# Gated attention on one static plan for both images, with the weight squares split between ScalarE and VectorE

### Which function is being tuned?

```python
xn = x / jnp.maximum(norm, EPS) * g
uv = jax.nn.silu(jnp.einsum('bnd,de->bne', xn, W_uv) + b_uv)
u, v, base = uv[..., :H], uv[..., H:2 * H], uv[..., 2 * H:]
q = base * gamma[0] + beta[0]
k = base * gamma[1] + beta[1]
qk = jnp.einsum('bns,bms->bnm', q, k) * jax.lax.rsqrt(jnp.float32(S))
attn = jnp.square(jax.nn.relu(qk))
gated = u * jnp.einsum('bnm,bmh->bnh', attn, v)
return jnp.einsum('bnh,hd->bnd', gated, W_o) + b_o
```

### What was edited?

One table, made when the program is built, lists for every pair of both images which pair's scores are made ahead and which further jobs each engine does there. The loops of the engines are unrolled along it. The projections run in two PSUM banks of their own, between the pairs; those of the second image are placed among the first image's blocks. The base is projected twice, once for the keys and once, block by block, for the query. The bias of the values enters as a matmul with a row of ones. GpSimd splits the rows instead of VectorE. ScalarE's Square writes the rounded weights directly to their own buffer, which has three slots instead of four, and VectorE squares the Relu's result again, in float32, and subtracts the rounded weights from that. In the cut below the engines' unchanged matmuls of scores and weighing are left out.

```diff
+PAIRS = BT // 2
+AHEAD = 3
+ALL_PAIRS = BATCH * CHUNKS * PAIRS
+def pair_of(g):
+    block, p = divmod(g, PAIRS)
+    return *divmod(block, CHUNKS), p
+def gated_plan():
+    last = BATCH * CHUNKS
+    jobs = [[] for _ in range(ALL_PAIRS + 1)]
+    opening = [(None, [], [("split", 0), ("split", 1), ("rows", 0), ("base", 0), ("query", 0), ("rows", 1), ("value", 0),
+                           ("split", 2), ("base", 1), ("rows", 2)]),
+               (None, [0, 1], [("value", 1), ("base", 2), ("split", 3)]),
+               (None, [2], [])]
+    for i in range(CHUNKS - 3):
+        jobs[2 * i].append(("rows", i + 3))
+        jobs[2 * i + 1].append(("base", i + 3))
+        if i + 4 < CHUNKS:
+            jobs[2 * i].append(("split", i + 4))
+    for c in range(2, CHUNKS):
+        jobs[2 * c - 3].append(("value", c))
+    jobs[6].append(("add", 0))
+    for c in range(CHUNKS):
+        first = c * PAIRS
+        at = 6 if c else PAIRS - 3
+        jobs[first + at - 2].append(("split", CHUNKS + c))
+        jobs[first + at].append(("rows", CHUNKS + c))
+        jobs[first + at + 2].append(("base", CHUNKS + c))
+        jobs[(CHUNKS - 1) * PAIRS + 2 * c + 3].append(("value", CHUNKS + c))
+    jobs[(CHUNKS - 1) * PAIRS + 1].append(("add", 1))
+    for n in range(last):
+        jobs[n * PAIRS + 4].append(("gate", n))
+        if n:
+            jobs[n * PAIRS - 8].append(("query", n))
+            jobs[n * PAIRS + 3].append(("stats", n - 1))
+    jobs[ALL_PAIRS].append(("stats", last - 1))
+    ticks = [(g if g < ALL_PAIRS else None, [g + AHEAD] if g + AHEAD < ALL_PAIRS else [], jobs[g])
+             for g in range(ALL_PAIRS + 1)]
+    return opening + ticks
...
-    SLOTS = 4
-    LASTQ = CHUNKS - 1
+    PLAN = gated_plan()
+    SLOTS = 3
+    BLOCKS_ALL = BATCH * CHUNKS
+    TURNS = [job for _, _, jobs in PLAN for job in jobs if job[0] in ("rows", "base", "query", "gate", "value")]
+    TURN = {job: i for i, job in enumerate(TURNS)}
+    TAKEN = [sum((other[0] == "rows") == (job[0] == "rows") for other in TURNS[:i + 1]) for i, job in enumerate(TURNS)]
+    ORDER = {kind: {job[1]: i for i, job in enumerate(j for _, _, jobs in PLAN for j in jobs if j[0] == kind)}
+             for kind in ("split", "base", "value")}
...
-        pair = m.sb("pair", [P, CT, 2 * C])
+        pair = m.sb("pair", [P, 2, CT, 2 * C])
+        xT = m.sb("xT", [P, CHUNKS, CH], F32R)
-        xT = attn_hi[:, 0, 0:CH]
-        base, vb = attn[:, 0, 0:CH], attn[:, 0, CH:2 * CH].rearrange("p (t c) -> p t c", c=GH)
-        q, k = attn[:, 1, 0:CH], attn[:, 1, CH:2 * CH]
-        vs = gated[:].rearrange("p (t c) -> p t c", c=GH)
-        pBase, pU, pV, pT = pS[:, 0, :], pS[:, 1, :], pS[:, 2, :], pS[:, 3, :]
+        pX = m.ps("pX", [P, 2, 512])
...
         @block.tensor
...
+            def project(kind, n, col):
+                turn_free((kind, n))
+                wait_taken(pe, TURN["rows", n])
+                pe.wait_ge(split_done, 1)
+                for w in (whi, wlo):
+                    last = pe.matmul(bank((kind, n)), w[:, col:col + GH], xT[:, n % CHUNKS, :], start=w is whi, stop=w is wlo)
+                last.then_inc(turn_ready, 1)
...
+                out = bank(("value", n))
+                pe.matmul(out.rearrange("p (t c) -> p t c", c=GH), ones[:], bcast(bvrow[:], 1, CT), start=True, stop=False,
+                          skip_group_check=True)
+                for t in range(CT):
                     for w in (whi, wlo):
+                        last = pe.matmul(out[:, t * P:(t + 1) * P], xT[:, n % CHUNKS, t * P:(t + 1) * P], w[:, GH:2 * GH],
+                                         start=False, stop=t == CT - 1 and w is wlo, skip_group_check=True)
+                last.then_inc(turn_ready, 1)
...
+            for now, ahead, jobs in PLAN:
+                opens = now is not None and now and now % PAIRS == 0
+                if now is None or opens:
+                    for g in ahead:
+                        scores(g)
+                if now is not None:
+                    weigh_values(now)
+                    if opens:
+                        project_out(now // PAIRS - 1)
+                    else:
+                        for g in ahead:
+                            scores(g)
+                elif jobs and jobs[0][0] == "stats":
+                    project_out(BLOCKS_ALL - 1)
+                for kind, n in jobs:
+                    if kind == "rows":
+                        turn_rows(n)
+                    elif kind in ("base", "query"):
+                        project(kind, n, 2 * GH)
+                    elif kind == "gate":
+                        project(kind, n, 0)
+                    elif kind == "value":
+                        project_values(n)
...
         @block.scalar
...
+            def take_query(n):
+                wait_ready(act, ("query", n))
+                if n:
+                    act.wait_ge(qlo_made, n)
+                act.activation(q[:], bank(("query", n)), ACT.Silu, bias=bcol[:, 2:3]).then_inc(taken_by_act, 1)
+                act.wait_ge(q_made, n + 1)
+                if n >= 2:
+                    act.wait_ge(scores_ready, (n - 1) * PAIRS)
+                act.activation(qhi[:, n % 2, :], q[:], ACT.Copy).then_inc(qhi_made, 1)
...
-                        act.activation(attn[:, slot % 2, :], banks, ACT.Relu).then_inc(relu_made, 1)
-                        gated_wait(relu_made, g + 3)
-                        act.activation(attn[:, slot % 2, :], attn[:, slot % 2, :], ACT.Square).then_inc(squared, 1)
+            def relu_square(g):
+                act.wait_ge(scores_ready, g + 1)
+                if g >= 2:
+                    act.wait_ge(lo_made, g - 1)
+                banks = pS[:, 2 * (g % 2):2 * (g % 2) + 2, :].rearrange("p j q -> p (j q)")
+                act.activation(attn[:, g % 2, :], banks, ACT.Relu).then_inc(relu_made, 1)
+                act.wait_ge(relu_made, g + 1)
+                if g >= SLOTS:
+                    act.wait_ge(pairs_summed, g - SLOTS + 1)
+                act.activation(attn_hi[:, g % SLOTS, :], attn[:, g % 2, :], ACT.Square).then_inc(hi_made, 1)
...
         @block.gpsimd
...
+            def split(n):
+                i = ORDER["split"][n]
+                if i:
+                    pool.wait_ge(pair_made, i)
+                pool.tensor_tensor(xn[:], XC[:, tiles_of(n), :], bcast(scale[:, tiles_of(n)], 2, C), ALU.mult).then_inc(xn_made, 1)
+                if i >= 2:
+                    wait_ready(pool, ("rows", n - 2))
+                pool.wait_ge(xn_made, i + 1)
+                pool.tensor_copy(pair[:, n % 2, :, 0:C].bitcast(F32R), xn[:]).then_inc(xhi_made, 1)
+                pool.wait_ge(xhi_made, i + 1)
+                pool.tensor_tensor(pair[:, n % 2, :, C:2 * C], xn[:], pair[:, n % 2, :, 0:C],
+                                   ALU.subtract).then_inc(pair_made, 1)
...
         @block.vector
...
-                def remainder(qb, p, between=lambda: None):
-                    g = (n0 + qb) * PAIRS + p
-                    gated_wait(squared, g + 1)
-                    gated_wait(pairs_summed, g + 1)
-                    dve.tensor_copy(attn_hi[:, p % SLOTS, :], attn[:, p % 2, :]).then_inc(hi_made, 1)
-                    between()
-                    gated_wait(pairs_summed, g + (1 + SLOTS - 2))
-                    gated_wait(hi_made, g + 1)
-                    dve.tensor_tensor(attn_lo[:, p % 2, :], attn[:, p % 2, :], attn_hi[:, p % SLOTS, :].bitcast(F32),
-                                      ALU.subtract).then_inc(lo_made, 1)
+            def take_rows(n):
+                wait_ready(dve, ("rows", n))
+                if n >= CHUNKS:
+                    for kind in ("value", "query", "gate"):
+                        wait_ready(dve, (kind, n - CHUNKS))
+                dve.tensor_copy(xT[:, n % CHUNKS, :], bank(("rows", n))).then_inc(taken_by_dve, 1)
...
+            def make_query(n):
+                own = q[:]
+                wait_taken(dve, TURN["query", n])
+                dve.tensor_scalar(own, own, gb[:, 0:1], gb[:, 2:3], ALU.mult, ALU.add).then_inc(q_made, 1)
+                dve.wait_ge(qhi_made, n + 1)
+                dve.tensor_tensor(qlo[:, n % 2, :], own, qhi[:, n % 2, :].bitcast(F32), ALU.subtract).then_inc(qlo_made, 1)
+            def value_rest(n):
+                c = n % CHUNKS
+                own = slice(c * CT, (c + 1) * CT)
+                dve.wait_ge(vhi_made, ORDER["value"][n] + 1)
+                dve.tensor_tensor(Vlo[:, own, :], vs[:], Vhi[:, own, :].bitcast(F32), ALU.subtract).then_inc(vlo_made, 1)
+            def remainder(g):
+                dve.wait_ge(hi_made, g + 1)
+                dve.tensor_tensor(attn[:, g % 2, :], attn[:, g % 2, :], attn[:, g % 2, :], ALU.mult).then_inc(squared, 1)
+                if g and g % PAIRS == 0:
+                    gate(g // PAIRS - 1)
+                if g >= 2:
+                    dve.wait_ge(pairs_summed, g - 1)
```

(225 more changed lines are left out.)

177 lines of the change are left out of this document (21 added, 156 removed).

### Where does the old version spend its time?

The page is one execution under the profiler, slowest core; times in us unless marked ns, Lnnn a source line. Parts: engine busy times, 40 slices in busy tenths (PEclk is TensorE's granted clock), DMA queues, the critical chain, the costliest instruction groups (busy, mean ns, idle before and its releaser), DMA issues. The chain is left out here.

```text
span 2298.4 us, 34531 instructions
## 1 busy us (share of the span) xinstructions
PE 2051.2 (89%) x10692; PEld 1188.0 (52%) x10692; DVE 1566.7 (68%) x1968; ACT 1391.8 (61%) x2106; POOL 637.7 (28%) x789
## 2 busy tenths in 40 slices
PE   5479999987999999388999999999999998589998
PEld 2368888875888887233333333232233333456655
DVE  4667777766777776578787788776766652676665
ACT  4357777755777776134656666767777676234443
POOL 3222342244222422513222220000000000057775
PEclk9579999987999999589999999999999999589999
DMA  3000000000000000100000000000000000277774
GB/s 85 0 1 0 0 0 0 0 0 0 0 0 0 0 0 0 34 22 11 15 8 15 18 8 9 1 8 8 1 8 8 8 15 1 68 166 180 175 168 102
DMA packets 40652, 65.59 MB, mean 29 GB/s; under 512 B 17091, under 2 KB 28003, under 8 KB 40547
## 3 DMA queue, kind: packets, MB, share of 16 engines
q1 hardware_dynamic: 39827, 64.09, 11.9%
q10 hardware_dynamic: 720, 0.13, 0.0%
HBM read 52.10 MB, written 2.36 MB: 24 GB/s over the span
## 5 line engine op out<-in xcount | busy, mean ns | idle before, releaser
L1424 DVE TENSOR_REDUCE ca.peaks<-ca.pM 128x2 f32<-128x1024 f32 (+3 forms) x576 | 627.7, 1132 | 253.9 <-PE ca.pM L1152 136.0
L1320 ACT ACTIVATE ca.probs<-ca.pS 128x512 f32<-128x512 f32 (+3 forms) x1152 | 591.5, 559 | 273.5 <-PE ca.pS L1171 200.9
L1171 PE MATMUL ca.pS<-ca.QT,ca.KT 99*128 99x512 bf16 (+3 forms) x1152 | 422.2, 372 | 34.9 <-ACT ca.probs L1320 30.8
L1152 PE MATMUL ca.pM<-ca.KT,ca.QT 96*128 96x512 bf16 (+3 forms) x1152 | 382.8, 373 | 30.1 <-DVE ca.peaks L1424 23.2
L572 ACT ACTIVATE ga.attn<-ga.pS 128x1024 f32<-128x1024 f32 x256 | 263.6, 1030 | 156.1 <-PE ga.pS L497 139.2
L721 DVE TENSOR_TENSOR ga.attn_lo<-ga.attn,ga.attn_hi 128x1024 fp32r<-128x1024 f32 x256 | 314.0, 1226 | 35.5
L717 DVE CAST ga.attn_hi<-ga.attn 128x1024 fp32r<-128x1024 f32 x256 | 179.0, 699 | 165.5 <-ACT ga.attn L574 165.5
L1191 PE MATMUL ca.pO<-ca.probs,ca.VA 128*32 128x512 f32 (+3 forms) x2304 | 290.7, 577 | 0.0
L574 ACT ACTIVATE ga.attn<-ga.attn 128x1024 f32<-128x1024 f32 x256 | 271.6, 1061 | 30.1
L1171 PEld LDWEIGHTS ca.pS<-ca.QT,ca.KT 99*128 99x128 bf16 x1152 | 110.6, 98 | 344.0 <-ACT ca.probs L1320 308.4
L1373 POOL TENSOR_TENSOR ca.squares<-all.XC 128x256 f32<-128x256 f32 x16 | 9.8, 613 | 768.7 <-DVE all.XC L1462 768.7
(11 more groups left out here) (254 smaller groups left out, 2836.9 us busy)
## 6 DMA issues: line engine op xcount, KB each, us to landing
ex.wb<-wd SPq DMA_DIRECT2D x48, 320.0 KB, 8.9
ex.wb<-wd SPq DMA_DIRECT2D x24, 512.0 KB, 9.0
ex.wb<-wd SPq DMA_DIRECT2D x16, 448.0 KB
ex.wb<-wd SPq DMA_DIRECT2D x40, 128.0 KB
tok.x<-x SPq DMA_DIRECT2D x16, 256.0 KB, 8.4
ca.QT<-ca.QP SPq DMA_DIRECT2D x32, 96.0 KB, 2.3
ca.QT<-ca.QP SPq DMA_DIRECT2D x32, 64.0 KB, 2.1
out<-all.H SPq DMA_DIRECT2D x8, 256.0 KB, 2.8
```

The lines of the kernel that those rows point to most:

```text
L1152: last = pe.matmul(pM[:, h, 0:keys], QT[0:STACK, n % 3, h, t * P:(t + 1) * P], KT[0:STACK, b, h // 2, c * CH:c * CH + keys], start=True, s ...
L1171: last = pe.matmul(pS[:, h % 2, q0:CH], KT[:, b, h // 2, (c * CT + t) * P:(c * CT + t + 1) * P], QT[:, n % 3, h, q0:CH], start=True, stop= ...
L1320: act.activation(probs[:, e % 2, hh, q0:CH], pS[:, hh % 2, q0:CH], ACT.Exp, scale=float(HD) ** -0.5).then_inc(probs_made, 1)
L1424: dve.tensor_reduce(peaks[:, t, 2 * k:2 * k + 2, c:c + 1].rearrange("p h c -> p (h c)"), pM[:, 2 * k:2 * k + 2, 0:keys], AX.X, ALU.max).th ...
```

### How long did it take before?

| what | value |
|---|---|
| median of 3 runs | 2301.51 us (2300.85 to 2303.61) |
| the profiled execution's own time | 2300.17 us |
| its span in the profile | 2298.4 us |
| TensorE busy | 2051.2 us (89%) |
| VectorE busy | 1566.7 us (68%) |
| ScalarE busy | 1391.8 us (61%) |
| GpSimd busy | 637.7 us (28%) |

### What did the forecast say?

VectorE was taken to bound the attention stage: 663 us of pairs, 59 of half-size operations and 80 of allowances after an opening to 100 end at 902, some 17 us sooner, giving 2284 us, range 2240 to 2330.

### What happened to the run time?

Slower: a run takes 4.9% more time than it did.

The changed kernel takes 2414.49 us in the median of 4 runs (2410.33 to 2416.37), beside 2301.93 us for the kernel before on the same chip: a ratio of 1.0486 with a 95% interval of 1.0468 to 1.0504. It is 113 us slower, where 17 us faster was forecast.

The account below looks back on a forecast made before the run.

Parts of the forecast that it names:

- TensorE's floor: Both images' attention stage: by TensorE alone, opening to 100, 697 us of blocks and 35 us of projections end near 832 us.
- The opening: Start of the stage: about 20 us are kept before the pairs, so first weights come near 100 us instead of 143.5.
- VectorE would need 2.59 us a pair: Attention pairs: product and subtraction at 1.226 us each plus 0.14 idle, 663 us in all, making VectorE the slower engine.
- ScalarE's projection work and the exchange for the query: Attention blocks: with two weight buffers ScalarE can't run ahead, which costs VectorE perhaps 2 us a block.
- the same in every block: All sixteen attention blocks: the forecast used one cost per block throughout, including 2 us and 3 us allowances.
- The sum: VectorE's attention time: 663 for pairs, 59 for half-size operations, 80 for allowances, 802 us after an opening to 100.
- GpSimd and VectorE share something: Attention blocks: GpSimd's operations stretch from 0.61 to 1.63 us beside VectorE; 3 us a block allowed in return.
- The named way to slower: Attention blocks: GpSimd's operations hold VectorE up in full, 54 us a block, about 2348 us; slower overall had chance 0.30.

### Why was the prediction wrong?

The forecast was 2284 us with a range to 2330; the kernel took 2414.5. The main cause is the order of work in the engines' queues. One plan lists for each pair g the projection jobs that every engine does there. VectorE comes to its part of such a job (a query, a row chunk or a value chunk) right after its pair g + 1, while ScalarE and TensorE come to theirs only after their work on pair g + 3. VectorE stands meanwhile, for 172 us in all, and the pairs behind it are late. With only VectorE's and ScalarE's later steps of the query put two to four pairs later, at the same amount of work, the kernel took 2347.9 us, 67 us less. With rows and values moved too, and GpSimd's split of the rows put ahead of its statistics, it took 2293.0 us, 122 us less: the whole loss of 113 us, and 0.4% under the kernel before. The second product in place of the cast added to the loss, as told below, but in that last run it is still there.

**That TensorE's floor would fall to an end of the stage at 832 us.** The premise, 43.6 us a block plus about 2 for the projections, held: with VectorE's and ScalarE's steps of the query put later a block of the second image takes 45.4 us. The opening was sized well too: ScalarE's first Relu of scores starts at 99.2 us instead of 143.5, where 100 was forecast. But the opening moved work rather than removing it: the first block took 95.7 us instead of 43.8, since it still holds five row chunks and six value chunks of its image. Opening and first block together end 11.7 us later than before.

**That VectorE would need 2.59 us a pair and be the slower engine.** The pair was sized well: product and subtraction took 1.28 and 1.26 us on average, and pairs without a job 2.5 to 2.9 us. As the slower engine VectorE was misjudged. It was busy for 326 of 398 us in the second image; with the jobs in the right order TensorE set a pace of 45.4 us a block although VectorE had the same work.

**That ScalarE's projection work and the exchange for the query would cost VectorE about 2 us a block.** This is the step that failed. Measured are 172 us of VectorE's waits at the projection jobs over 16 blocks, 10.7 a block. Before it scales a query VectorE waits 3.5 us in the second image and 4.0 to 5.5 in blocks 1 to 6, before a row chunk mostly 6.5 (of which TensorE itself stands 4.3 for GpSimd), and before a value chunk's remainder mostly 3.1 to 4.8. The forecast allowed for the work of the hand-off (ScalarE takes 0.67 us for the Silu and 0.63 for the rounding) and not for the distance between the two engines' places in the plan. In the second image a pair with a query took 7.9 us; once the steps lay later it took 2.7, and the two pairs that hold the steps 3.1 to 3.2.

**That it would be the same in every block.** The sum allowed 50.1 us a block for all sixteen. The eight blocks of the second image took 49.9 on average, the seven before them 62.1 and the first 95.7. The agreement in the second image is in part luck: the sum had 2 us of waits and 3 us for what GpSimd and VectorE share, and the trace shows 4.5 us of waits and 0.3. Nearly all projections of both images' chunks fall into the first eight blocks, and most of them bring a wait.

**That GpSimd and VectorE share something, at 3 us a block to VectorE.** Something is shared, but outside the first block the cost went mostly the other way. VectorE's products and subtractions took 23 us longer in all than at 1.226 us each, where 48 were allowed, and 14 of these 23 us fell into the first block. In the second image (650 to 1000 us) they take 1238 and 1232 ns on average; GpSimd's statistics of one finished block take 20.5 us there, against 13.8 with VectorE's cast back. (In the kernel before they took 17.5 us in most blocks, 3.2 of it gaps between the operations where the changed kernel has 1.3, but nothing waited for them.) In the first image the split of the next image's rows is queued behind these statistics, comes late, and TensorE stands for it 4.3 us a chunk. With the cast put back alone the kernel took 2350.5 us, 64 us less; with that split merely put ahead of the statistics, 2384.8 us, 30 us less. Four small sums of GpSimd's statistics beside VectorE, in the changed kernel:

```profile
753.81 1.23 DVE L777 TENSOR_TENSOR ga.attn<-ga.attn 128x1024 f32<-128x1024 f32 x1 [0.31 <-ACT ga.attn_hi L649]
753.90 5.24 POOL L698 TENSOR_TENSOR ga.folded<-ga.folded 128x64 f32<-128x64 f32 x4
755.14 1.23 DVE L783 TENSOR_TENSOR ga.attn_lo<-ga.attn,ga.attn_hi 128x1024 fp32r<-128x1024 f32 x1
759.22 0.20 POOL L698 TENSOR_TENSOR ga.sums<-ga.folded 128x4 f32<-128x4 f32 x1
```

GpSimd's small sums, 0.2 to 0.3 us alone, last 1.2 to 1.3 us when they start during VectorE's 1.23 us. In the first block, where GpSimd makes most of the keys of its own image besides, VectorE is held up in its turn (two places, of two lines each):

```profile
147.56 1.58 POOL L691 TENSOR_TENSOR ga.klo<-ga.base,ga.khi 128x512 fp32r<-128x512 f32 x1
147.94 2.28 DVE L777 TENSOR_TENSOR ga.attn<-ga.attn 128x1024 f32<-128x1024 f32 x1
152.80 5.53 POOL L732 TENSOR_TENSOR all.H<-all.H,gw.bo 128x2048 f32<-128x2048 f32 x1
154.03 5.40 DVE L783 TENSOR_TENSOR ga.attn_lo<-ga.attn,ga.attn_hi 128x1024 fp32r<-128x1024 f32 x1
```

A page of the Trainium skill bears on this: "SBUF — State Buffer", section "Who interferes with whom", says that a VectorE instruction with two inputs in SBUF and a GpSimd instruction that reads SBUF contend for one port pair, which is an exclusive lock, and that the order of issue decides who is kept out. The trace agrees: the product that starts at 147.94 ends 1.1 us after GpSimd's subtraction does, and the subtraction that starts at 154.03 ends 1.1 us after GpSimd's long addition does.

**The named way to slower, 2348 us.** In it each of GpSimd's operations holds VectorE up in full, in every block. Something of the kind happened in the first block (14 us) and at the second long addition of the output bias (a product of 5.5 us), and hardly in the second image (0.3 us a block). The time came out 66 us worse than this rival by another way.

What stays open: the first block. It takes 95.6 us even with everything else mended, and no run moved its row or value chunks. The trace divides its 95.7 us in the changed kernel: VectorE's own work about 50 us, its waits at the projection jobs 31, held up by GpSimd 14. What another plan for it would give back is not shown. Nor was the second product set against the cast with the split ahead in both. The nearest two runs have VectorE's steps later in both, one with the product and the split ahead (0.9962), the other with the cast and the split in its place (0.9917); they put the product at about 10 us. Most of it lies in the first block, 95.6 us against 86.7, and 16 times the 0.53 us by which the product is longer than the cast is 8.5. It could be up to 9.4 us more, if the split ahead took away the waits that TensorE still has for it with the cast.

### What carries over to other kernels?

When a job that passes from engine to engine is put into one common plan of a software pipeline, each engine's step must be placed by where that engine stands in the pipeline, not under the same index for all: here VectorE, two pairs behind ScalarE, did its step two pairs later at almost no cost (a block of 45.4 us in the second image), and in place each job cost 4 to 7 us. Size a hand-off by where producer and consumer stand in their queues, and only then by its instructions. And moving one wait can uncover another: with the rows later, VectorE had less idle time beside GpSimd's statistics, these grew from 16.8 to 19.6 us, and TensorE's wait for GpSimd grew from 4.3 to 7.1 us a chunk. A slow helper's urgent work belongs ahead of its patient work.

### What did the runs show of the hardware?

GpSimd's short operations slowed down by how full VectorE's queue was, while VectorE hardly noticed them: nineteen operations of statistics took 7.2 us with VectorE idle at the end of the stage, and in the second image 13.8 us beside cast and subtraction and 20.5 to 23.5 us beside product and subtraction back to back, where VectorE's two instructions averaged 1.23 to 1.24 us. Larger operations of GpSimd did hold VectorE up: a product took 2.28 us beside a GpSimd subtraction of 128x512, and a product or subtraction 5.4 to 5.5 us beside an addition of 128x2048. TensorE's mean granted clock was lower where TensorE waited more: 0.92 over blocks 1 to 7 and 0.98 over the second image of the changed kernel, and 1.00 in 650 to 950 us with all jobs later, where TensorE was busy for all 300 us.
